# Experts on sorted token rows instead of all experts on all tokens

## The edit

Each token row is sent only to its two experts. The two choices are found on VectorE as one-hot rows; matmuls with an upper triangle and with ones count how many rows of each expert stand ahead; from that each (token, choice) gets a row number in a buffer `xs_dram` of 23 blocks of 128 rows, in which each block belongs to one expert, and each block gets the row of its expert's weights. GpSimd sends the 16 x 128 rows with indirect DMAs, SyncE reads them back as blocks and loads the weights of each block at an address read from a register. Experts are then six groups of up to four blocks, with plain float32 products; results go to `ys_dram`, and 16 indirect DMAs fetch them in token order. The two results are weighted on VectorE. In the order of blocks all six groups come ahead of the eight dense blocks. `xs_dram` is cleared by one DMA from ScalarE's queue in slot 8. The gate rows, the high and low parts of expert weights and of the second norm's output are gone. The causal mask of the last two items is put into the scores by TensorE instead of into the probabilities by GpSimd, and the low part of `h` is made on VectorE.

```diff
+    NS = 2 * B + NE - 1
+    NG = (NS + 3) // 4
...
-        BLOCKS = [(c, j) for c in range(NC) for j in (*range(ND, NJ), *range(ND))]
-        EARLY = {NI + GAP: (0,), NI + GAP + 1: (1,), NI + GAP + 2: (2, 3), NI + GAP + 3: (4, 5),
-                 NI + GAP + 4: (6, 7), NI + GAP + 5: (8, 9), NI + GAP + 6: (10, 11), NI + GAP + 7: (12, 13)}
+        BLOCKS = [("experts", g) for g in range(NG)] + [("dense", c, j) for c in range(NC) for j in range(ND)]
+        EARLY = {NI + GAP + 3: (0,), NI + GAP + 4: (1,), NI + GAP + 5: (2,), NI + GAP + 6: (3,), NI + GAP + 7: (4,)}
+        PE_MASKED = NI - 2
+        WEIGHTS = {4: (0,), 5: (1,), 6: (2,), 7: (3,)}
+        SENT = [(k, b) for b in range(B) for k in range(2)]
+        SEND_AT = {NI + GAP - 1: (0, 6), NI + GAP: (6, 16)}
...
+            def expert_weights(g):
+                sp.wait_ge(owner_set, 1)
+                for j in blocks_of(g):
+                    row = sp.value_load(owner_i[0:1, j:j + 1], min_val=0, max_val=(NE - 1) * P)
+                    sp.dma_start(ew[:, j, :], expert_w[bass.DynSlice(row, P), :]).then_inc(ew_in[g], 16)
+            def sorted_in(g):
+                sp.wait_ge(xs_out, 16 * len(SENT))
+                sp.wait_ge(sk_ready, 2 * NI)
+                js = blocks_of(g)
+                sp.dma_start(xs[:, js[0]:js[-1] + 1, :],
+                             xs_dram.rearrange("(j p) d -> p j d", p=P)[:, js[0]:js[-1] + 1, :]).then_inc(xs_in[g], 16)
+            def sorted_out(g):
+                sp.wait_ge(ye_sb, g + 1)
+                js = blocks_of(g)
+                sp.dma_start(ys_dram.rearrange("(j p) d -> p j d", p=P)[:, js[0]:js[-1] + 1, :],
+                             y_sb[:, g % 2, 0:len(js) * D].rearrange("p (j d) -> p j d", d=D)).then_inc(ys_out[g % 2], 16)
...
+                if n == NI + GAP:
+                    expert_weights(0)
+            expert_weights(1)
+            expert_weights(2)
+            sorted_in(0)
+            sorted_in(1)
+            for g in range(2, NG):
+                if g > 2:
+                    expert_weights(g)
+                sorted_in(g)
+            for g in range(NG):
+                sorted_out(g)
...
+            def send_rows(lo, hi):
+                if lo == 0:
+                    pool.wait_ge(rows_set, 1)
+                    pool.wait_ge(xs_zero, 16)
+                    pool.wait_ge(ln2_ready, B)
+                for k, b in SENT[lo:hi]:
+                    n = B * k + b
+                    pool.indirect_dma_start(xs_dram[:, :], bass.IndirectOffsetOnAxis(ap=row_i[:, n:n + 1], axis=0),
+                                            xn2[:, b, :], None).then_inc(xs_out, 16)
+            def fetch_rows():
+                for t in range(2):
+                    pool.wait_ge(ys_out[t], 16 * (NG // 2))
+                pool.wait_ge(pv_done, 2 * NI)
+                for b in range(B):
+                    for k in range(2):
+                        n = B * k + b
+                        pool.indirect_dma_start(yg[:, k, b, :], None, ys_dram[:, :],
+                                                bass.IndirectOffsetOnAxis(ap=row_i[:, n:n + 1], axis=0))\
+                            .then_inc(yg_in[b], 16)
...
-                at(mask_probs, self_at(n - 2), 0)
+                at(mask_probs, self_at(n - 2) if n - 2 - GAP < PE_MASKED else None, 0)
                 at(normalise, item_at(n - 4))
-                at(split_x, X_OF.get((n, 0)) if n > 4 else None)
...
+                if n in SEND_AT:
+                    send_rows(*SEND_AT[n])
+            fetch_rows()
...
+            def clear_sorted():
+                act.wait_ge(zero_set, 1)
+                act.dma_start(xs_dram.rearrange("(j p) d -> p j d", p=P),
+                              zeros[:, :].rearrange("p (j d) -> p j d", j=1).broadcast_to([P, NS, D])).then_inc(xs_zero, 16)
+            def take_y(g):
+                act.wait_ge(down_ready, E0 + g + 1)
+                if g >= 2:
+                    act.wait_ge(ys_out[g % 2], 16 * (g // 2))
+                n = P * len(blocks_of(g))
+                act.copy(y_sb[:, g % 2, 0:n], f_ps[:, 0:n]).then_inc(ye_sb, 1)
...
+            def sorted_transpose(g):
+                pe.wait_ge(xs_in[g], 16)
+                pe.wait_ge(*((xe_sb, g) if g else (maxrow_ready, NI)))
+                for t, j in enumerate(blocks_of(g)):
+                    mm = pe.transpose(x_ps[:, cols(t)], xs[:, j, :], ident[:, :])
+                mm.then_inc(xe_full, 1)
+            def up_experts(J, g):
+                pe.wait_ge(xe_sb, g + 1)
+                pe.wait_ge(ew_in[g], 16 * len(blocks_of(g)))
+                up_free(J)
+                for n in range(2):
+                    for t, j in enumerate(blocks_of(g)):
+                        at_c = 4 * P * n + P * t
+                        mm = pe.matmul(hu_ps[J % 2][:, at_c:at_c + P], ew[:, j, cols(n)], xsT[:, g % 2, cols(t)],
+                                       start=True, stop=True)
+                mm.then_inc(up_ready, 1)
+            def down_experts(J, g):
+                pe.wait_ge(g_ready, J + 1)
+                pe.wait_ge(*((ye_sb, g) if g else (rows_set, 1)))
+                for t, j in enumerate(blocks_of(g)):
+                    mm = pe.matmul(f_ps[:, cols(t)], g_buf[:, J % 3, cols(t)], ew[:, j, cols(2)], start=True, stop=True)
+                mm.then_inc(down_ready, 1)
...
+            def add_experts(b):
+                if b == 0:
+                    dve.wait_ge(probs_set, 1)
+                    dve.wait_ge(pv_done, 2 * NI)
+                dve.wait_ge(yg_in[b], 32)
+                dve.tensor_scalar(yg[:, 1, b, :], yg[:, 1, b, :], prob[:, 1, b:b + 1], None, ALU.mult).then_inc(second_mul, 1)
+                dve.wait_ge(second_mul, b + 1)
+                dve.scalar_tensor_tensor(out=moe[:, b, :], in0=yg[:, 0, b, :], scalar=prob[:, 0, b:b + 1],
+                                         in1=yg[:, 1, b, :], op0=ALU.mult, op1=ALU.add).then_inc(moe_sum, 1)
...
-            for J in range(N_EARLY, NC * NJ):
+            for J in range(N_EARLY, NB):
                 ff_block(J)
-            add_moe(NC - 1)
+            for c in range(NC):
+                for b in range(4 * c, 4 * c + 4):
+                    add_experts(b)
+                scale_moe(c)
+            for c in range(NC):
+                add_moe(c)
+            finish(0)
             for part in range(2):
                 finish_half(part)
```

More of the change, by code:

```diff
@@ L7 @@
 F32R = mybir.dt.float32r
+I32 = mybir.dt.int32
 BF16 = mybir.dt.bfloat16
@@ L125, in build @@
-        cmp = sb("cmp", [P, 2, 4, NE, NE])
+        gate_w = sb("gate_w", [P, ND * P])
+        up_w = sb("up_w", [P, ND * P])
+        gate_hi = sb("gate_hi", [P, ND * P], F32R)
+        gate_lo = sb("gate_lo", [P, ND * P], F32R)
+        up_hi = sb("up_hi", [P, ND * P], F32R)
+        up_lo = sb("up_lo", [P, ND * P], F32R)
+        down_w = sb("down_w", [P, ND, D])
+        logits = sb("logits", [P, B, NE])
+        ew = sb("ew", [P, NS, 3 * P])
+        shift = sb("shift", [P, B, NE])
+        ex = sb("ex", [P, B, NE])
@@ new lines, in build @@
+        r_max = sb("r_max", [P, B])
+        sel_w = sb("sel_w", [P, B, NE])
+        sel_mx = sb("sel_mx", [P, 2, B])
+        rest = sb("rest", [P, B, NE])
+        second = sb("second", [P, B])
+        chosen = sb("chosen", [P, 2, B, NE])
+        both_bf = sb("both_bf", [P, B, NE], BF16)
+        prob = sb("prob", [P, 2, B])
+        prob_sum = sb("prob_sum", [P, B])
+        prob_e = sb("prob_e", [P, B])
+        over = sb("over", [P, NE, NE])
+        n_blocks = sb("n_blocks", [P, NE])
+        offs = sb("offs", [P, NE, NE])
@@ new lines, in build @@
+        off = sb("off", [P, NE])
+        row_at = sb("row_at", [P, B, NE])
+        places = sb("places", [P, 2, B, NE])
+        row_f = sb("row_f", [P, 2 * B])
+        row_i = sb("row_i", [P, 2 * B], I32)
+        ends = sb("ends", [1, NE])
+        past = sb("past", [1, NS, NE])
+        owner = sb("owner", [1, 2, NS])
+        owner_i = sb("owner_i", [1, NS], I32)
+        NK = NE * NE + NE + NS * NE
+        steps_i = sb("steps_i", [P, NK], I32)
+        steps = sb("steps", [P, NK])
+        by_128 = steps[:, 0:NE * NE].rearrange("p (e k) -> p e k", e=NE)
@@ L126, in build @@
+        first_of = steps[:, NE * NE:NE * NE + NE]
+        block_at = steps[0:1, NE * NE + NE:].rearrange("p (j e) -> p j e", j=NS)
         before = sb("before", [P, NE, NE])
-        gates = sb("gates", [P, NC, NE, 4])
+        upper_bf = sb("upper_bf", [P, P], BF16)
+        zeros = sb("zeros", [P, D])
+        xsT = sb("xsT", [P, 2, 4 * P])
+        y_sb = sb("y_sb", [P, 2, 4 * P])
         sil = sb("sil", [P, 2, 4 * P])
         g_buf = sb("g_buf", [P, 3, 4 * P])
-        gateT = sb("gateT", [4 * NE, NC, P])
@@ L132, in build @@
[L132 to L137, removed]
+        xs = terms[:, :, :, :, :].rearrange("p f r n c -> p (f r n c)")[:, 0:NS * D].bitcast(F32)\
+            .rearrange("p (j d) -> p j d", d=D)
```

(162 more changed lines are left out.)

263 lines of the change are left out of this document (111 added, 152 removed).

## The program it belongs to

```python
x = x + xattn(layernorm(x), ctx, ...)            # 16 heads of 8
n = layernorm(x)
x = x + dense_path(n) + sparse_path(n)

def dense_path(x):                               # causal attention, 16 heads
    ...
    h = x + rmsnorm(o @ wo, attn_norm_w)
    ffn = silu(h @ w1) * (h @ w3) @ w2           # 128 -> 512 -> 128
    return h + rmsnorm(ffn, ff_norm_w)

def sparse_path(x):
    probs = softmax(xt @ router_w)               # 8 experts
    topw, topi = top_k(probs, 2)
    g = silu(einsum('td,edh->eth', xt, ew1)) * einsum('td,edh->eth', xt, ew3)
    eo = einsum('eth,ehd->ted', g, ew2)          # each expert 128 -> 128 -> 128
    sel = take_along_axis(eo, topi[:, :, None], axis=1)
    return rmsnorm(sum(topw[:, :, None] * sel, axis=1), moe_norm_w)
```

## Baseline

| | |
|---|---|
| median of 3 runs | 192.32 us (189.59 to 193.82) |
| profiled execution | 190.68 us, span 188.9 us |
| TensorE matmuls / weight loads | 160.1 us (85%) / 114.6 us (61%) |
| VectorE | 121.0 us (64%) |
| ScalarE | 83.1 us (44%) |
| GpSimd | 106.0 us (56%) |
| DMA moved | 16.85 MB, mean 89 GB/s |

### Its profile

How to read it: one execution, slowest core, us unless ns; L and a number is a source line. 1 busy time by engine, 2 the same in 40 slices (tenths; PEclk the granted TensorE clock), 3 DMA queues, 4 the chain that set the end, 5 groups by cost and what they waited for, 6 DMA issues and landing times. The chain is left out here.

```text
span 188.9 us, 4393 instructions
## 1 busy us (share of the span) xinstructions
PE 160.1 (85%) x1617; PEld 114.6 (61%) x1617; DVE 121.0 (64%) x218; ACT 83.1 (44%) x217; POOL 106.0 (56%) x199
## 2 busy tenths in 40 slices
PE   7687895799888998998599977759979999999990
PEld 2345453466565655554366555528868888888870
DVE  5639674437857597866974656776657348876354
ACT  2221474245566334656242765534153272622360
POOL 6640999334679996868563449999426324200053
PEclk9999999859999999999955999999999999999997
DMA  5858359400005023130410014350910000010001
GB/s 178 267 178 282 86 167 302 152 14 9 15 19 182 17 72 127 46 135 10 154 45 2 19 27 153 138 180 17 406 43 0 0 3 0 0 56 0 3 2 57
DMA packets 11926, 16.85 MB, mean 89 GB/s; under 512 B 1472, under 2 KB 8448, under 8 KB 11648
## 3 DMA queue, kind: packets, MB, share of 16 engines
q1 hardware_dynamic: 11040, 13.61, 20.7%
q10 hardware_dynamic: 864, 2.95, 5.3%
HBM read 8.53 MB, written 0.56 MB: 48 GB/s over the span
## 5 line engine op out<-in xcount | busy, mean ns | idle before, releaser
L1093 DVE TENSOR_REDUCE negmax<-s_ps 128x8 f32<-128x1024 f32 x30 | 36.5, 1217 | 22.1 <-PE s_ps L868 21.8
L655 ACT ACTIVATE probs<-t_ps 128x1024 f32<-128x1024 f32 x32 | 32.7, 1023 | 37.1 <-PE t_ps L893 37.1
L868 PEld LDWEIGHTS s_ps<-terms 31*128 31x128 f32 x240 | 17.6, 207 | 18.4 <-issue 11.0
L868 PE MATMUL s_ps<-terms 31*128 31x128 f32 x240 | 22.1, 307 | 4.5 <-DMA terms<-parts 3.0
L893 PE MATMUL t_ps<-terms 32*128 32x128 f32 x256 | 23.4, 305 | 0.9 <-DMA terms<-maxrow 0.9
L909 PE MATMUL o_ps<-probs,v_flat 128*32 128x128 f32 x512 | 22.2, 295 | 0.8 <-POOL probs L488 0.7
L488 POOL TENSOR_SCALAR_AFFINE_SELECT probs<-probs 128x1024 f32<-128x1024 f32 x16 | 17.7, 1111 | 7.7 <-ACT probs L655 5.9
L893 PEld LDWEIGHTS t_ps<-terms 32*128 32x128 f32 x256 | 18.8, 206 | 2.6 <-issue 1.3
L1101 DVE RECIPROCAL rl<-l_sb 128x128 f32<-128x128 f32 x16 | 15.1, 946 | 7.8 <-DMA l_sb<-o_sb 6.2
L495 POOL TENSOR_TENSOR on<-o_sb,rl 128x256 f32<-128x256 f32 x16 | 11.6, 727 | 14.8 <-DVE rl L1101 14.8
L481 POOL TENSOR_SCALAR ms<-ss 128x1 f32<-128x1 f32 (+2 forms) x15 | 4.7, 310 | 22.4 <-ACT junk L703 21.8
(11 more groups left out here) (191 smaller groups left out, 359.4 us busy)
## 6 DMA issues: line engine op xcount, KB each, us to landing
terms<-parts SPq DMA_DIRECT2D x15, 256.0 KB, 2.6
terms<-parts SPq DMA_DIRECT2D x16, 128.0 KB, 2.1
probs<-gates_dram SPq DMA_DIRECT2D x2, 1024.0 KB, 6.0
gate_rows<-gates_dram SPq DMA_DIRECT2D x2, 768.0 KB, 4.3
l_sb<-o_sb SPq DMA_DIRECT2D x32, 32.0 KB, 1.8
gate_w<-in_gate ACTq DMA_DIRECT2D x1, 768.0 KB, 5.7
up_w<-in_up ACTq DMA_DIRECT2D x1, 768.0 KB, 4.2
down_w<-in_down ACTq DMA_DIRECT2D x1, 768.0 KB, 5.6
```

The source lines that it names most:

```text
L655: act.activation(probs[:, i % 2, P * h:P * (h + 8)], t_ps[:, :], ACT.Exp, scale=SCALE)\
L868: mm = pe.matmul(s_out[:, at_c:at_c + P], of[:, 0, c], of[:, 1, c], start=not causal, stop=True, skip_group_check=causal)
L1093: dve.tensor_reduce(negmax[:, i % 2, 8 * half:8 * (half + 1)], max_bank(u)[:, :].rearrange("p (h k) -> p h k", h=8), AX_X, ALU.max, negate ...
```

## Timing with the edit

Slower: a run takes 16.5% more time than it did.

The changed kernel takes 221.52 us (median of 4 runs, 219.06 to 225.07), the kernel before 190.95 us beside it (4 runs, 187.18 to 193.82). The ratio, taken from the fast executions of each kernel alone, is 1.165, with a 95% interval of 1.132 to 1.199. It is slower by about 30 us. Executions of one kernel spread over 2 to 5% here: in six profiled executions whose program is the same up to item 12 of attention, that item's row sums came anywhere from 111.8 to 118.4 us. So experiments are given with median and range and are compared by stages that are counted from a mark inside each execution.

A forecast was written before the change was run, and what follows sets the result against it. TensorE was taken to set the time where the change acts: experts from about 140 to 161, dense blocks to 179, fetches to 182, about 12 us of end, span 194. Forecast 195 us, range 181 to 213.

The forecast's parts named there:

- slower by over 2%: Whole kernel: the changed kernel takes over 2% longer than the one before; chance 0.48.
- The sends push back GpSimd's last normalisations a few us: End of attention: 16 row sends hold GpSimd for 19 us around 112 to 133, delaying its last normalisations a few us.
- Experts start about 140: After the last attention projection: the expert groups were to begin at about 140 us.
- The experts take 17 us and 4 of loads; dense blocks 8 x 2.30: Behind attention: experts take 17 us plus about 4 of weight loads, to 161; eight dense blocks of 2.30 end at 179.
- Fetches 2 + 16 x 1.2 us, then 12 us of end: After the experts: row fetches end at 182 (2 + 16 x 1.2), then about 12 us of serial weighting, squares, scaling, adding.
- TensorE alone would gain some 10 us after attention: TensorE after attention: 36.8 us of dense experts removed, about 10 already between attention steps, about 17 added; gain some 10 us.
- The half clock: Rival in the experiments: low TensorE clock from 109 to 160 us a main cause; fillers would gain over 6; no chance given.
- The small products of the experts: Rival in the experiments: the experts' small matmuls set the time; above 198 us with transfers out of the way; no chance given.

## Afterwards

### Why the prediction was wrong

The prediction was 195 us with 181 to 213, and slower by over 2% as the likeliest case. The direction held, the size did not: 221.5 us.

**The main cause.** The expert work used to need nothing but the second norm's output, so TensorE ran it in the gaps of attention. Now its input goes through a chain of transfers that other work shares in fixed program order, and TensorE waits for it at both ends. The count starts at a mark, the second transfer of the row sums of attention item 12 on SyncE, where the two profiled executions are nearly level (111.30 us before, 112.70 after). From there to the end it is 77.6 us in the kernel before and 105.0 in the changed one. With the 16 indirect sends left out it was 12.1 us shorter; with only SyncE's eight weight loads moved ahead of the last row sums, 7.9 us; with the 16 indirect fetches replaced by two plain loads, 5.7 us. With sends and indirect fetches gone and the weights loaded early from fixed addresses it was 78.9 us: 26.1 of the 27.4 us are this traffic and where it stands in the queues of GpSimd and SyncE. The whole time says the same less sharply: that last kernel took 197.0 us, where the changed kernel took 221.5 and the one before 191.0, so 24.5 of 30.5 us came back.

**"The sends push back GpSimd's last normalisations a few us": the step that failed.** The price of one send was right, 1.27 us against 1.2 forecast. But the sends stand in GpSimd's order ahead of a mask and of normalisations that attention waits for: TensorE waits 4.56 us for that mask behind the first six sends and 7.96 us for a normalisation behind the other ten. In place of a few us it was 12 us: with the sends left out the last softmax reciprocal came 19.3 instead of 31.5 us behind the mark. The prediction treated 19 us of GpSimd as nearly free when its tasks there sit on attention's chain, item after item.

**"Experts start about 140": 154.85.** Beside the sends, the weight loads of the second and third group and the read-back stand in SyncE's program behind the last row sums. The prediction gave the wait for the 23 loads as 4 us within the experts' stage; they took 1.0 us each, and eight of them fell ahead of that stage, 8.05 us in one piece.

**"The experts take 17 us and 4 of loads; dense blocks 8 x 2.30": 22.3 instead of 21 us, and 21.9 instead of 18.4.** A group of four blocks takes 3.27 us in steady run, of which the up part is 1.9 us, and the first one 5.48 us, much of it at a granted clock of 0.50. The dense stage still carries the last two groups' down projections and a wait of 1.21 us up to 193.57, which ends as ScalarE's copy of the first half's sums (192.89, 0.58 us) does. The late start (15 us) and these two stages (1.3 and 3.5 us) put the last matmul at 199.1 instead of 179 us.

**"Fetches 2 + 16 x 1.2 us, then 12 us of end": the price was right, the start was not.** The fetches are 1.25 us apart, from 185.69 to 205.66, and the last landed near 207.1. But the first went out 8.5 us behind the experts' stage, not 2: the last group's down projection runs at 180.99, behind the second dense block's up part, and its rows are stored to memory at 182.4. From that stage's end to the last landing it was 29.9 us where 21 were forecast. The span ends 10.6 us later, near the 12 of the forecast. That 1.2 us fitted was good luck: it was taken between a bare issue and a full landing, while what each fetch costs is the time for which it holds GpSimd, 0.95 us busy and 0.30 us between two of them. The Trainium skill, in "DMA: Bandwidth & Descriptors", section "Anatomy of one DMA — SWDGE (gpsimd) path", gives 2.0 us plus the bytes at 436 GB/s for one DMA from GpSimd's queue; for the 64 KB here that would be an estimate of 2.15 us, and the trace agrees roughly, with medians of 2.3 and 2.5 us to landing.

**"TensorE alone would gain some 10 us after attention": about 6, and most of it ahead of the experts.** In the kernel with no sends, plain fetches and early loads the stretch from the mark to the last matmul is 66.5 us, in the kernel before 72.5. Of the removed 16 blocks of 2.3 us, six (not about 10 us but 13.8) had run ahead of 138 us in attention's gaps (first matmuls at 114.60, 121.65, 127.54, 129.83, 132.80 and 135.09), and six groups of 3.3 us and more came in. So attention's part got 4.6 us shorter (22.1 instead of 26.7) and the part behind it only 1.4. The end, 12.4 instead of 5.1 us, takes these 6 us back. So this design, with its transfers off the path, came out 1.3 us behind the kernel before from the mark on and about 3% slower as a whole, not ahead of it.

**The rivals.** The half clock looks guilty: the granted clock was 0.54 on average from the mark to the experts where the kernel before had 1.00. It does not explain the loss. Fourteen filler matmuls in TensorE's wait for the first rows raised it, yet it fell again within the first group and the rest shrank by only 0.4 us; a first group at full clock was not reached, and the rows bound it at 2.2 us. In the attention ahead of it TensorE is busy only 13.1 of 20.5 us from the mark to item 14's reciprocal, and that stretch took the same 20.5 us at a mean clock of 0.58 and, in the run with fillers, of 0.50. And with the transfers out of the way the clock was as low (0.58) and yet the experts started 22.1 us behind the mark instead of 42.2. What a higher clock would give once the transfers are gone stays open: there TensorE was busy 16.36 of 16.63 us of attention at 0.52, and the same work took 15.2 us at 0.85, in the kernel with the sends left out, plain fetches and eight weight loads moved. Why the clock was lower than in the kernel before was not settled either. The small products of the experts are no cause of the 27.4 us: their stage stayed at 22 us in every run while the sum fell from 105.0 to 78.9.

### What to carry to other kernels

Before removing arithmetic from the busiest engine, ask what that arithmetic fills: work that depends on nothing and sits in another chain's gaps is worth less than its busy time, and data-dependent work that replaces it cannot sit there. Price each new transfer twice, by its landing and by how long it holds the queue that issues it, and then read in program order which waits of the old chain stand behind it. Place an independent issue ahead of a blocking wait rather than behind it: for eight weight loads that alone was 8 us here. It holds only while the wait is long enough to hide the issues: with the sends gone as well, the same eight loads at the same place held back the last row sums, which went out 9.5 us after the ones before instead of 2.1.

### What was not expected of the hardware

An indirect DMA of 128 rows of 512 bytes holds GpSimd for 0.95 to 0.96 us; the next starts 1.27 us after it for sends and 1.25 us for fetches. A load at an address from a register costs SyncE 1.0 us per piece in a row (eight in 8.05 us); the same loads at fixed addresses took it 0.53 us each (two in 1.06 us).

After TensorE had idled 3.49 us up to 109.09, the granted clock was 0.69 from 109 to 111 us and 0.50 from 111 to 115, with TensorE busy nearly throughout. It read 1.00 from 117 to 119, most of which TensorE idled, and 0.50 from 120 to 160 us, in which matmuls filled 18 of 40 us. It read 0.53 from 160 to 161 and 1.00 from 161 on, after the first group's matmuls had run from 156.75 without a gap. In the run with fillers 4.8 us of filler matmuls raised it to 1.00, it still read 1.00 in the 3 us of idling behind them, and 0.50 from 159 on, once the first group's up part ran. So a reading over an idle stretch says little of the work behind it, and fillers that ended before the awaited data arrived bought next to nothing here.

One thing stays open. In all runs of the changed form the row sums of item 6 of attention came 9 to 12 us after those of item 5, in the kernel before 6.1 us. The clearing of the row buffer (1,472 KB, 7.4 us to landing) is issued just then, at 54.88 us; a transfer of 8 KB issued at 54.89 is waited for until 59.30. But with the clearing in six pieces over six slots the spacing was 9.8 us as well, at a lower clock, so the cause was not settled. It may be part of what is lost ahead of the mark: the changed kernel's profiled execution comes to item 12 only 1.4 us later than the kernel before (112.70 and 111.30 us), but five others with the same program up to there come 0.5 to 7.1 us later.
